# Normalized x written straight to its kept place by VectorE, and TensorE's first stage unrolled

## The chip, the cores and the metric

One core of a Trainium2 chip. The metric is the device time of one execution in microseconds (us). Engines: TensorE (PE), VectorE (DVE), ScalarE (ACT), GpSimd (POOL), and SyncE (SP), whose queue issues nearly all loads and stores.

## The reference

Two batches of x, each 2048 rows of 512 in float32, go through one conditioned attention block with 16 heads of 32:

```python
xn = _layernorm(x, norm_scale, norm_bias)
q = xn @ Wq + bq;  k = xn @ Wk + bk;  v = xn @ Wv + bv
k = jnp.where(mask, -jnp.inf, k);  v = jnp.where(mask, 0.0, v)
q = softmax(q, over the 32 of a head);  k = softmax(k, over the 2048 rows)
attn = jnp.einsum('bhse,bhsd->bhed', k, v)
y = jnp.einsum('bhtd,bhed->bhte', q, attn)          # back to rows of 512
scale, shift = split(silu(emb) @ film_emb_W + film_emb_b)
h = _layernorm(y, film_norm_scale, film_norm_bias) * (1 + scale) + shift
out = x + silu(h) @ film_out_W + film_out_b
```

## The kernel before

Every matmul with 512 columns is made of three, on a high and a low part of each operand (`three`, L1026: high with high, then low weights with high, then high with low). ScalarE rounds to the high part, VectorE or GpSimd subtracts to get the low part. Work goes by tiles of 128 rows, 16 per batch.

Each batch has three stages.

The first goes tile by tile. VectorE takes mean and variance (`stats`, L678), GpSimd makes 1/sqrt of the variance (`rstd_x`, L350), and VectorE normalizes (`normalize`, L685) in place in `xs`, a buffer of two tiles. TensorE transposes the tile (`transpose_z`, by the helper at L1034), ScalarE and VectorE split it into `zT_high` (L487) and `zT_low` (L690), and TensorE projects k and q (`project_k`, `project_q`, L1028 to L1030). VectorE takes k out with a running maximum over k (L696, L706) and q out with its maximum per head (L712, L715); GpSimd subtracts that (`q_shift`, L355), ScalarE takes exp (`exp_q`, L497) into the one buffer `es` (`exp_q` in the rows), VectorE sums it per head and inverts (L719, L723), GpSimd scales (`q_norm`, L360), TensorE transposes it (`transpose_e`, L1034) and ScalarE keeps that in `eq` (`eT_keep`, L502).

ScalarE also copies each normalized tile from `xs` to `z32`, where all 16 tiles of the batch stay for the second stage. Tiles 0 and 1 of batch 1 are normalized in `z32` itself and need no copy:

```python
def z_keep(i, u):
    act.wait_ge(z_ready, n0 + i + 1)
    a.activation(z32[:, i, :], xs[:, u, :], ACT.Copy).then_inc(z_kept, 1)
```

The second stage (Gram) multiplies the normalized tiles with exp(k), tile after tile; the third multiplies with the attention matrix, normalizes y, applies silu and the output projection, and adds x. The end of batch 0's third stage overlaps with the first tiles of batch 1.

`z32` serves as scratch too, where tiles of z are not yet or no longer needed: nb times Wk in tiles 4 to 7, bias rows in 8 and 9, and in the third stage y, silu, x plus bias and the output in 4 to 9, 14 and 15. This is why ScalarE, ahead of copies in batch 1, waits until the third stage of batch 0 has used and stored these tiles.

The order of the work is written out by hand for each engine, with semaphores between engines; each engine runs its own list in order. The first stage's middle is a loop on the chip (`Fori`, two tiles per turn) on each engine; on TensorE it covers tiles 4 to 13 (L1128), on VectorE and ScalarE it starts at tile 4 or 6. In batch 0 the steps ahead of the loops also prepare the weights: on ScalarE `high_parts("k")`, `high_parts("q")` and, behind the step for tile 3, `high_parts("o")` (L472); GpSimd subtracts for the low parts of Wo (`w_low_parts`, L334), two ahead of `q_norm(2)` and `q_shift(3)`, two behind the rstd of tile 6. VectorE, just ahead of its loop, splits the conditioning vector (128 x 16) in three short operations (L830, L832, L835).

On SyncE, `load_p1` loads the next tile of x into `xs`; it waits for the transposes of the tile that lies there (`t_done`) and for its copy (`z_kept`). At the end of batch 0, `next_zT` (L638) takes the transposed first tiles of batch 1 out in two halves, the first of which signals `z_kept`, so that its count comes out right.

Of the kernel before, what the change touches and what calls it, by code (L numbers as in the profile page):

```python
# [24 lines left out]
ACT = mybir.ActivationFunctionType  # L25
AX = mybir.AxisListType

P = 128
# [6 lines left out]
def cond_block(nc, x, emb, mask, ns, nb, wq, bq, wk, bk, wv, bv, wf, bf, fs, fb, wo, bo, out):  # L35
    B, SEQ, D = x.shape
    E = emb.shape[1]
    TILES = SEQ // P
    C = D // P
# [9 lines left out]
    with ExitStack() as ctx:  # L49
# [3 lines left out]
        def sem(name):  # L53
            return ctx.enter_context(nc.semaphore(name))
# [7 lines left out]
        z32 = sb("z32", [P, TILES, D])  # L62
# [64 lines left out]
        def y_bank(u):  # L127
# [16 lines left out]
        next_in = [sem("next_x_in_0"), sem("next_x_in_1")]  # L144
        mneg_s, emb_ready, film_row, filmT, film_ready = (
            sem(n) for n in ("mneg_s", "emb_ready", "film_row", "filmT", "film_ready"))
        mv_ready, ve_s, rstd_ready, z_ready, z_kept, te_kept = (
            sem(n) for n in ("mv_ready", "ve_s", "rstd_ready", "z_ready", "z_kept", "te_kept"))
        t_done, zTh_ready, zTl_ready = sem("t_done"), sem("zTh_ready"), sem("zTl_ready")
        k_done, k_evac, kmax_s, q_done, q_evac, qmax_s, qsub_s, eq_ready = (  # L150
            sem(n) for n in ("k_done", "k_evac", "kmax_s", "q_done", "q_evac", "qmax_s", "qsub_s", "eq_ready"))
# [58 lines left out]
        def x_arrived(eng, b, i, u, p4):  # L210
            eng.wait_ge(x_in[u], 16 * (b * LOADS + p4 * TILES // 2 + 1) + 8 * (i - u))

        def z_at(b, i, u):

            return z32[:, i, :] if b and isinstance(i, int) and i < 2 else xs[:, u, :]

# [4 lines left out]
        def _(sp):  # L221
# [18 lines left out]
            for b in range(B):  # L240
                n0 = b * TILES

                def load_p1(i, u):
                    sp.wait_ge(t_done, n0 + i - 1)
                    sp.wait_ge(z_kept, n0 + i - 1)
                    load_x(b, i, u)

                if b == 0:
# [23 lines left out]


                for i in range(2):
                    sp.wait_ge(t_done, n0 + TILES)
                    sp.wait_ge(z_kept, n0 + TILES)
                    load_x(b, i, i)
                if b + 1 < B:

# [168 lines left out]
        def _(act):  # L448
# [32 lines left out]
            for b in range(B):  # L481
# [5 lines left out]
                    a.activation(zT_h[:, u, :, :], PS[:, 4 + u, :].rearrange("p (c t) -> p c t", c=C),  # L487
                                 ACT.Copy).then_inc(zTh_ready, 1)

                def z_keep(i, u):  # L490
                    act.wait_ge(z_ready, n0 + i + 1)
                    a.activation(z32[:, i, :], xs[:, u, :], ACT.Copy).then_inc(z_kept, 1)

                def exp_q(i, u):
                    act.wait_ge(qsub_s, n0 + i + 1)
                    need(act, te_done, n0 + i)
# [7 lines left out]
                if b == 0:  # L504
                    zT_high(0, 0)
                    high_parts("k")
                    z_keep(0, 0)
                    zT_high(1, 1)
                    z_keep(1, 1)
                    high_parts("q")  # L510
                    nb_times("k")
                    nb_times("q")
                    z_keep(2, 0)
                    zT_high(2, 0)
                    nb_times("v")
                    act.wait_ge(emb_in, 16)
                    for batch in range(B):
                        a.activation(emb_g[:, :, batch], emb_s[:, batch, :], ACT.Silu).then_inc(emb_ready, 1)
                    exp_q(0, 0)
                    z_keep(3, 1)  # L520
                else:

                    act.wait_ge(yn_ready, n0)
                    z_keep(2, 0)
                    zT_high(2, 0)
                    exp_q(0, 0)
                    z_keep(3, 1)

                def p1_step(i, u):
                    zT_high(i + 1, 1 - u)  # L530
                    if b == 0 and isinstance(i, int) and i == 2:
                        scale_v()
                    exp_q(i - 1, 1 - u)
                    eT_keep(i - 2, u)
                    z_keep(i + 2, u)

                for i in range(2, 6):
                    if b == 0 and i == 2:
                        act.wait_ge(nbsum_s, C - 1)
                        act.wait_ge(cps_done, 1)  # L540
                    if b and i == 2:
                        act.wait_ge(ts_done, n0)
                    if b and i == 4:
                        act.wait_ge(sl_ready, n0)
                        act.wait_ge(o_ready, n0)
                        for slot in range(2):
                            act.wait_ge(out_st[slot], 8 * n0)
                    p1_step(i, i % 2)
                    if b == 0 and i == 3:
                        high_parts("o")  # L550
# [81 lines left out]
                def next_zT(i):  # L632

                    act.wait_ge(t_done, n0 + TILES + i + 1)

                    for half, signal in enumerate((z_kept, zTh_ready)):
                        cols = slice(half * C // 2, (half + 1) * C // 2)
                        a.activation(zT_h[:, i, cols, :],  # L638
                                     PS[:, 4 + i, half * D // 2:(half + 1) * D // 2].rearrange("p (c t) -> p c t", t=P),
                                     ACT.Copy).then_inc(signal, 1)  # L640

                def silu(i, u):
                    act.wait_ge(ts_done, n0 + i + 1)
# [19 lines left out]
        def _(dve):  # L663
# [6 lines left out]
            def stats(b, i, u):  # L670

                slot = u
                if first_of_next(b, i):
                    dve.wait_ge(next_in[i], 16 * b)
                    slot = 2 + i
                else:
                    x_arrived(dve, b, i, u, False)
                v.bn_stats(bst[:, slot, :], z_at(b, i, u))  # L678
                dve.drain()
                v.bn_aggr(mv[:, slot, :], bst[:, slot, :]).then_inc(mv_ready, 1)  # L680

            def normalize(b, i, u):
                slot = 2 + i if first_of_next(b, i) else u
                dve.wait_ge(rstd_ready, b * TILES + i + 1)
                v.tensor_scalar(z_at(b, i, u), z_at(b, i, u), mv[:, slot, 0:1], rstd[:, slot:slot + 1],  # L685
                                ALU.subtract, ALU.mult).then_inc(z_ready, 1)

            def zT_low(b, i, u):
# [59 lines left out]
            for b in range(B):  # L748
# [58 lines left out]
                if b == 0:  # L807
# [25 lines left out]
                                    ALU.subtract).then_inc(emb_s1, 1)  # L833
                    v.tensor_copy(emb_hl[:, :, 2, :], emb_g[:, :, :]).then_inc(emb_s1, 1)
                    v.tensor_copy(emb_hl[:, :, 3, :], emb_wide[:, :, 0, :]).then_inc(emb_s1, 1)  # L835
                with dve.Fori(2 if b == 0 else 1, TILES // 2 - 1) as pair:
                    for u in range(2):
                        dve_step(pair * 2 + u, u)
# [186 lines left out]
        def _(pe):  # L1025
# [6 lines left out]
            def transposes(bank, src):  # L1032
                for c in range(C):
                    last = nc.tensor.transpose(PS[:, bank, c * P:(c + 1) * P], src[:, c * P:(c + 1) * P], ident[:, :])  # L1034
                return last
# [7 lines left out]
            def transpose_z(b, i, u):  # L1043
                pe.wait_ge(z_ready, b * TILES + i + 1)
                need(pe, zTl_ready, b * TILES + i - 1)
                transposes(4 + u, z_at(b, i, u)).then_inc(t_done, 1)

            pe.wait_ge(ident_s, 2)
            pe.wait_ge(vec01_in, 32)
# [3 lines left out]
            for b in range(B):  # L1053
# [50 lines left out]
                def p1_step(i, u):  # L1104
                    transpose_z(b, i + 1, 1 - u)
                    project_k(i, u)
                    transpose_e(i - 2, u)
                    project_q(i, u)

                for i in range(2, 4):  # L1110
# [14 lines left out]
                    transpose_e(i - 2, i % 2)  # L1125
                    if b == 0 and i == 3:
                        pe.wait_ge(cv_s, 2)
                with pe.Fori(2, TILES // 2 - 1) as pair:  # L1128
                    for u in range(2):
                        p1_step(pair * 2 + u, u)  # L1130
                transpose_z(b, TILES - 1, 1)
                project_k(TILES - 2, 0)
                transpose_e(TILES - 4, 0)
# [181 lines left out]
```

## Time and profile before

| | |
|---|---|
| Median of three runs | 495.73 us (495.09 to 495.98) |
| Profiled execution | 495.95 us, span of the trace 493.9 us |
| TensorE busy | 463.5 us (94%), 2360 matmuls |
| VectorE, GpSimd, ScalarE busy | 336.4 (68%), 279.7 (57%), 231.4 us (47%) |
| Granted TensorE clock, mean | 0.997 of full speed |

All times in the rows count from the start of the span, so 2.05 us lie outside. A busy TensorE is one with matmuls in flight. An engine's idle time matters only where the chain to the end passes through it.

### The profile page before, as it was taken

How to read it: one execution, taken by the hardware profiler on the slowest of the kernel's cores; microseconds unless marked ns; L12 is line 12 of the kernel's file. 1: busy time of each engine (PE TensorE's matmuls, PEld its weight loads, DVE VectorE, ACT ScalarE, POOL GpSimd, SP SyncE). 2: the span in 40 equal slices, each digit the busy share in tenths (PEclk: the TensorE clock that was granted, in tenths of full speed). 3: DMA queues.
4: the chain of work that ended last, by engine and by line, in shares of the span. 5: the costliest groups of instructions: out<-in, count | busy, mean ns of one | idle time of the engine just before them, and what ended most of it. 6: DMA issues, size and time to landing. Idle time of an engine off the chain costs nothing.

```text
span 493.9 us, 7682 instructions
## 1 busy us (share of the span) xinstructions
PE 463.5 (94%) x2360; PEld 378.5 (77%) x2360; DVE 336.4 (68%) x592; ACT 231.4 (47%) x449; POOL 279.7 (57%) x326
## 2 busy tenths in 40 slices
PE   4986999998879999999999999999989999999997
PEld 3765788886757777788888878888867787788885
DVE  5779988886878744555565788888788552555553
ACT  5873333332757642655542443333446752355553
POOL 2466544445578621777793244444377980587772
PEclk9999999999989999999999999999999999999999
DMA  8701111101032310233432111111100000043333
GB/s 255 258 23 43 29 37 42 42 23 46 27 97 84 116 58 1 77 122 130 133 130 94 42 47 39 42 42 42 42 1 1 2 0 1 13 137 127 129 129 106
DMA packets 19395, 34.73 MB, mean 70 GB/s; under 512 B 2572, under 2 KB 2600, under 8 KB 19368
## 3 DMA queue, kind: packets, MB, share of 16 engines
q1 hardware_dynamic: 19352, 34.38, 21.7%
q8 instruction: 15, 0.25, 0.2%
q14 instruction: 12, 0.10, 0.1%
q10 hardware_dynamic: 16, 0.00, 0.0%
HBM read 25.99 MB, written 8.39 MB: 70 GB/s over the span
## 4 chain that ended last, share of the span: by engine, by line
PE 78%; DVE 11%; POOL 4%; ACT 3%; issue 3%; DVEq 1%; DMA 1%; ACTq 0%; POOLq 0%
PE PS L1028 20%; PE PS L1030 20%; PE PS L1029 20%; PE PS L1034 8%; PE PS L1242 5%; PE PS L1193 2%; PE PS L1270 1%; POOL z_low L395 1%; POOL k L401 1%; DVE xs L685 1%; DVE colbuf L706 1%; ACT z L648 1%; DVE colbuf L869 1%; PE PS L1178 1%; PE PS L1180 1%
## 5 line engine op out<-in xcount | busy, mean ns | idle before, releaser
L648 ACT ACTIVATE z<-PS,filmB,filmA 128x128 f32<-128x128 f32 x128 | 48.1, 457 | 67.8 <-PE PS L1034 67.8
L360 POOL TENSOR_TENSOR exp_q<-exp_q,rq 128x512 f32<-128x512 f32 x28 | 29.4, 1050 | 72.1 <-DVE rq L723 72.1
L395 POOL TENSOR_TENSOR z_low<-z,z_high 128x512 fp32r<-128x512 f32 x32 | 44.3, 1390 | 20.1 <-ACT z_high L573 20.1
L497 ACT ACTIVATE exp_q<-eq 128x512 f32<-128x512 f32 (+1 forms) x32 | 20.2, 633 | 75.2 <-PE PS L1034 57.2
L1028 PE MATMUL PS<-Wk_high,zT_high 128*128 128x512 f32 x128 | 53.9, 421 | 0.1
L1028 PE MATMUL PS<-Wo_high,ek_high 128*128 128x512 f32 x128 | 53.0, 414 | 1.0 <-POOL ek_low L421 0.8
L1028 PE MATMUL PS<-Wq_high,zT_high 128*128 128x512 f32 x128 | 52.8, 412 | 0.0
L981 DVE TENSOR_TENSOR z<-PS,z 128x512 f32<-128x512 f32 x32 | 22.1, 691 | 44.5 <-PE PS L1030 44.5
L421 POOL TENSOR_TENSOR ek_low<-z,ek_high 128x512 fp32r<-128x512 f32 x30 | 38.7, 1289 | 24.2 <-ACT ek_high L654 24.1
L1028 PE MATMUL PS<-ek_high,z_high 128*128 128x512 f32 x128 | 51.6, 403 | 0.0
L1030 PE MATMUL PS<-Wk_high,zT_low 128*128 128x512 f32 x128 | 51.0, 398 | 0.0
L1029 PE MATMUL PS<-Wk_low,zT_high 128*128 128x512 f32 x128 | 50.8, 397 | 0.0
L1030 PE MATMUL PS<-ek_high,z_low 128*128 128x512 f32 x128 | 50.6, 396 | 0.0
L1029 PE MATMUL PS<-ek_low,z_high 128*128 128x512 f32 x128 | 50.6, 395 | 0.0
L1030 PE MATMUL PS<-Wo_high,ek_low 128*128 128x512 f32 x128 | 50.3, 393 | 0.0
L1030 PE MATMUL PS<-Wq_high,zT_low 128*128 128x512 f32 x128 | 50.3, 393 | 0.0
L1029 PE MATMUL PS<-Wo_low,ek_high 128*128 128x512 f32 x128 | 50.0, 391 | 0.0
L1029 PE MATMUL PS<-Wq_low,zT_high 128*128 128x512 f32 x128 | 50.0, 390 | 0.0
L429 POOL TENSOR_TENSOR z<-xs,bo_rows 128x512 f32<-128x512 f32 x32 | 41.1, 1288 | 1.7 <-DMA xs<-in_x 1.7
L401 POOL TENSOR_TENSOR k<-k,k_max_rows 128x512 f32<-128x512 f32 x28 | 37.9, 1360 | 7.2 <-ACT k_max_rows L591 7.2
L355 POOL TENSOR_TENSOR eq<-eq,q_max 128x512 f32 (+1 forms) x28 | 29.7, 1059 | 20.5 <-DVE q_max L715 20.5
L487 ACT ACTIVATE zT_high<-PS 128x512 fp32r<-128x512 f32 x30 | 17.9, 596 | 41.2 <-PE PS L1034 41.0
(137 smaller groups left out, 1084.2 us busy)
## 6 DMA issues: line engine op xcount, KB each, us to landing
xs<-in_x SPq DMA_DIRECT2D x62, 256.0 KB, 2.7
out<-z SPq DMA_DIRECT2D x32, 256.0 KB, 2.0
z<-in_L_cond_film_emb_W SPq DMA_DIRECT2D x16, 256.0 KB, 2.8
k<-in_L_cond_Wk SPq DMA_DIRECT2D x4, 256.0 KB, 4.6
k<-in_L_cond_Wq SPq DMA_DIRECT2D x4, 256.0 KB, 6.6
eq<-in_L_cond_Wv SPq DMA_DIRECT2D x1, 1024.0 KB, 8.0
eq<-in_L_cond_film_out_W SPq DMA_DIRECT2D x1, 1024.0 KB, 8.3
z<-in_x SPq DMA_DIRECT2D x2, 256.0 KB, 4.3
```

The lines of the kernel that those rows point to most:

```text
L355: g.tensor_tensor(heads(eq[:, i, :]), heads(eq[:, i, :]), per_head(qm[:, u, :]), ALU.subtract).then_inc(qsub_s, 1)
L360: g.tensor_tensor(heads(es[:, :]), heads(es[:, :]), per_head(rq[:, u, :]), ALU.mult).then_inc(en_ready, 1)
L395: g.tensor_tensor(z_l[:, i % RING, :], z32[:, i, :], z_h[:, i % RING, :].bitcast(F32), ALU.subtract).then_inc(zl_ready, 1)
L401: g.tensor_tensor(k32[:, i, :], k32[:, i, :], M_sb[:, :], ALU.subtract).then_inc(ks_ready, 1)
L421: g.tensor_tensor(ek_l[:, u, :], s32[:, u, :], ek_h[:, u, :].bitcast(F32), ALU.subtract).then_inc(sl_ready, 1)
L429: g.tensor_tensor(xb[:, u, :], xs[:, u, :], bo_b[:, :], ALU.add).then_inc(xb_ready, 1)
L648: a.activation(s32[:, u, c * P:(c + 1) * P], PS[:, 6, c * P:(c + 1) * P], ACT.Silu, bias=filmB[:, c, b:b + 1], scale=filmA[:, c, b:b + 1]) ...
L1028: nc.tensor.matmul(out_ps, lh, rh, start=start, stop=False)
L1029: nc.tensor.matmul(out_ps, lh, rl, start=False, stop=False)
L1030: return nc.tensor.matmul(out_ps, ll, rh, start=False, stop=stop)
L1034: last = nc.tensor.transpose(PS[:, bank, c * P:(c + 1) * P], src[:, c * P:(c + 1) * P], ident[:, :])
L1242: last = nc.tensor.matmul(y_bank(u)[:, j, :], eq[:, i, j * P:(j + 1) * P], R32[:, j, :], start=True, stop=True)
```

## The change

VectorE's `normalize` writes its result to `z32[:, i, :]`, for every tile. `z_keep` and the semaphore `z_kept` are gone, and `next_zT` is one instruction. TensorE transposes from `z32`; since it would need an address that moves with the loop, its part of the first stage is written out tile by tile. SyncE loads the next tile of x once the normalize of the tile in that buffer is done (`z_ready`). The waits on the third stage of batch 0 that stood ahead of ScalarE's copies stand ahead of VectorE's loop in batch 1.

```diff
                 def load_p1(i, u):
-                    sp.wait_ge(t_done, n0 + i - 1)
-                    sp.wait_ge(z_kept, n0 + i - 1)
+                    sp.wait_ge(z_ready, n0 + i - 1)
                     load_x(b, i, u)
...
-                def z_keep(i, u):
-                    act.wait_ge(z_ready, n0 + i + 1)
-                    a.activation(z32[:, i, :], xs[:, u, :], ACT.Copy).then_inc(z_kept, 1)
-
...
                     exp_q(i - 1, 1 - u)
                     eT_keep(i - 2, u)
-                    z_keep(i + 2, u)
 
                 for i in range(2, 6):
-                    if b == 0 and i == 2:
-                        act.wait_ge(nbsum_s, C - 1)
-                        act.wait_ge(cps_done, 1)
-                    if b and i == 2:
-                        act.wait_ge(ts_done, n0)
-                    if b and i == 4:
-                        act.wait_ge(sl_ready, n0)
-                        act.wait_ge(o_ready, n0)
-                        for slot in range(2):
-                            act.wait_ge(out_st[slot], 8 * n0)
                     p1_step(i, i % 2)
...
-                    for half, signal in enumerate((z_kept, zTh_ready)):
-                        cols = slice(half * C // 2, (half + 1) * C // 2)
-                        a.activation(zT_h[:, i, cols, :],
-                                     PS[:, 4 + i, half * D // 2:(half + 1) * D // 2].rearrange("p (c t) -> p c t", t=P),
-                                     ACT.Copy).then_inc(signal, 1)
+                    a.activation(zT_h[:, i, :, :], PS[:, 4 + i, :].rearrange("p (c t) -> p c t", c=C),
+                                 ACT.Copy).then_inc(zTh_ready, 1)
...
-                v.tensor_scalar(z_at(b, i, u), z_at(b, i, u), mv[:, slot, 0:1], rstd[:, slot:slot + 1],
+                v.tensor_scalar(z32[:, i, :], x_at(b, i, u), mv[:, slot, 0:1], rstd[:, slot:slot + 1],
                                 ALU.subtract, ALU.mult).then_inc(z_ready, 1)
...
+                if b:
+
+                    dve.wait_ge(ts_done, n0)
+                    dve.wait_ge(sl_ready, n0)
+                    for slot in range(2):
+                        dve.wait_ge(out_st[slot], 8 * n0)
                 with dve.Fori(2 if b == 0 else 1, TILES // 2 - 1) as pair:
...
-                transposes(4 + u, z_at(b, i, u)).then_inc(t_done, 1)
+                transposes(4 + u, z32[:, i, :]).then_inc(t_done, 1)
...
-                with pe.Fori(2, TILES // 2 - 1) as pair:
-                    for u in range(2):
-                        p1_step(pair * 2 + u, u)
+                for i in range(4, TILES - 2):
+                    p1_step(i, i % 2)
```

ScalarE, batch 0, from the transposed tile 4 to exp of tile 3, ahead of the loop. Before:

```order
L487 ACTIVATE zT_high<-PS 128x512
L497 ACTIVATE exp_q<-eq 128x512
L502 ACTIVATE eq<-PS 128x512
L492 ACTIVATE z<-xs 128x512
L472 ACTIVATE Wo_high<-eq 128x512 x4
L487 ACTIVATE zT_high<-PS 128x512
L497 ACTIVATE exp_q<-eq 128x512
```

The same place in the change (its own line numbers):

```order
L485 ACTIVATE zT_high<-PS 128x512
L491 ACTIVATE exp_q<-eq 128x512
L496 ACTIVATE eq<-PS 128x512
L470 ACTIVATE Wo_high<-eq 128x512 x4
L485 ACTIVATE zT_high<-PS 128x512
L491 ACTIVATE exp_q<-eq 128x512
```

The copy of tile 5 is gone; the four high parts of Wo stand directly behind the kept exp(q).

VectorE, batch 0, from the three short operations into the loop, up to k of the loop's first tile (`emb_high_low` is the split conditioning vector). Before:

```order
L830 CAST emb_high_low<-emb_g 128x8x2
L832 TENSOR_TENSOR emb_high_low<-emb_g,emb_high_low 128x8x2
L834 CAST emb_high_low<-emb_g 128x8x2
L835 CAST emb_high_low<-emb_zero 128x8x2
L836 UNCONDITIONAL_BRANCH
L836 ISA
L678 BN_STATS bn_parts<-xs 128x6
L680 BN_AGGR mean_var<-bn_parts 128x2
L690 TENSOR_TENSOR zT_low<-PS,zT_high 128x512
L684 REGISTER_ALU
L685 TENSOR_SCALAR xs<-xs,mean_var,rstd 128x512
```

And in the change:

```order
L804 CAST emb_high_low<-emb_g 128x8x2
L806 TENSOR_TENSOR emb_high_low<-emb_g,emb_high_low 128x8x2
L808 CAST emb_high_low<-emb_g 128x8x2
L809 CAST emb_high_low<-emb_zero 128x8x2
L816 UNCONDITIONAL_BRANCH
L816 ISA
L652 BN_STATS bn_parts<-xs 128x6
L654 BN_AGGR mean_var<-bn_parts 128x2
L664 TENSOR_TENSOR zT_low<-PS,zT_high 128x512
L658 REGISTER_ALU
L659 ISA
L659 TENSOR_SCALAR z<-xs,mean_var,rstd 128x512
```

The order is the same; the normalize writes `z`, and one register instruction (ISA) is added ahead of it for the address.

## Rows read from the trace of the kernel before

**Rows 1.** The page: busy time per engine, and the chain's shares by engine.
```profile
PE 463.5 (94%) x2360; PEld 378.5 (77%) x2360; DVE 336.4 (68%) x592; ACT 231.4 (47%) x449; POOL 279.7 (57%) x326
...
PE 78%; DVE 11%; POOL 4%; ACT 3%; issue 3%; DVEq 1%; DMA 1%; ACTq 0%; POOLq 0%
```
**Rows 2.** Busy by stretch: window, length, engines with counts, clock, DMA share, GB/s.
```profile
54.00:118.00 64.00, 64.00 (x319) 52.76 (x318) 53.06 (x101) 23.36 (x42) 28.58 (x41) 1.00 0.11 33
201.00:250.00 49.00, 49.00 (x289) 42.29 (x288) 28.02 (x51) 24.82 (x59) 39.80 (x50) 1.00 0.38 124
300.00:358.00 58.00, 58.00 (x291) 47.88 (x290) 48.08 (x91) 20.80 (x39) 24.49 (x34) 1.00 0.13 41
```
**Rows 3.** TensorE's waits, 30 to 54 us: total, times, longest.
```profile
PE PS L1034 <- DVE xs L685: 3.7, 3, 2.0
```
**Rows 4.** Timeline, ScalarE: start, length, operation, count, [idle before <- releaser].
```profile
42.08 0.58 ACT L502 ACTIVATE eq<-PS 128x512 f32<-128x512 f32 x1
43.43 0.63 ACT L492 ACTIVATE z<-xs 128x512 f32<-128x512 f32 x1 [0.77 <-DVE xs L685]
43.97 2.18 ACT L472 ACTIVATE Wo_high<-eq 128x512 fp32r<-128x512 f32 x4
```
**Rows 5.** Timeline, GpSimd, the same stretch.
```profile
44.66 2.98 POOL L334 TENSOR_TENSOR Wo_low<-eq,Wo_high 128x512 fp32r<-128x512 f32 x2 [3.08 <-ACT Wo_high L472]
47.59 1.05 POOL L360 TENSOR_TENSOR exp_q<-exp_q,rq 128x512 f32<-128x512 f32 x1
48.60 1.07 POOL L355 TENSOR_TENSOR eq<-eq,q_max 128x512 f32<-128x512 f32 x1
```
**Rows 6.** Timeline, TensorE: transposes of exp(q) of tile 2, of tile 6.
```profile
48.77 0.65 PE L1034 MATMUL PS<-ident,exp_q 128*128 128x128 f32 x4 [1.91 <-POOL exp_q L360]
...
53.03 0.66 PE L1034 MATMUL PS<-ident,xs 128*128 128x128 f32 x4 [0.86 <-DVE xs L685]
```
**Rows 7.** Timeline, VectorE, from normalize of tile 5 to that of tile 6.
```profile
42.86 0.54 DVE L685 TENSOR_SCALAR xs<-xs,mean_var,rstd 128x512 f32<-128x512 f32 x1
...
45.16 0.24 DVE L723 RECIPROCAL rq<-q_sum 128x16 f32<-128x16 f32 x1
...
46.67 1.00 DVE L830 CAST emb_high_low<-emb_g 128x16 fp32r<-128x16 f32 x1
...
47.71 0.97 DVE L832 TENSOR_TENSOR emb_high_low<-emb_g,emb_high_low 128x16 fp32r<-128x16 f32 x1
...
48.67 1.02 DVE L835 CAST emb_high_low<-emb_zero 128x16 fp32r<-128x16 f32 x1
49.61 0.68 DVE L678 BATCH_NORM_STATS2 bn_parts<-xs 128x6 f32<-128x512 f32 x1
...
51.48 1.49 DVE L685 TENSOR_SCALAR xs<-xs,mean_var,rstd 128x512 f32<-128x512 f32 x1 [0.35 <-POOL rstd L350]
```
**Rows 8.** Groups by line: ScalarE's copies; busy us, mean ns | idle before.
```profile
L492 ACT ACTIVATE z<-xs 128x512 f32 (+1 forms) x30 | 18.7, 624 | 5.2 <-DVE xs L685 5.1
```
**Rows 9.** Timelines of SyncE's queue (last stores) and VectorE, batch 1.
```profile
263.71 6.26 SPq L289 DMA_DIRECT2D out<-z  x2
...
277.33 0.69 DVE L678 BATCH_NORM_STATS2 bn_parts<-xs 128x6 f32<-128x512 f32 x1
```
**Rows 10.** Timelines of SyncE's queue, VectorE and TensorE in the prologue.
```profile
6.68 0.70 SPq L239 DMA_DIRECT2D z<-in_L_cond_bq  x1
10.92 1.32 SPq L223 DMA_DIRECT2D xs<-in_x  x2
...
12.48 2.74 DVE L732 SCALAR_TENSOR_TENSOR Wq_low<-k,vec_c,Wq_high 128x512 fp32r<-128x512 f32 x4 [0.23 <-ACT Wq_high L468]
...
14.72 0.39 PE L1028 MATMUL PS<-Wq_high,zT_high 128*128 128x512 f32 x1
```
**Rows 11.** The page: DMA queues (packets, MB) and loads (count, KB, us to landing).
```profile
q8 instruction: 15, 0.25, 0.2%
...
xs<-in_x SPq DMA_DIRECT2D x62, 256.0 KB, 2.7
```

More of the change, by code:

```diff
@@ L146, in cond_block @@
             sem(n) for n in ("mneg_s", "emb_ready", "film_row", "filmT", "film_ready"))
-        mv_ready, ve_s, rstd_ready, z_ready, z_kept, te_kept = (
-            sem(n) for n in ("mv_ready", "ve_s", "rstd_ready", "z_ready", "z_kept", "te_kept"))
+        mv_ready, ve_s, rstd_ready, z_ready, te_kept = (
+            sem(n) for n in ("mv_ready", "ve_s", "rstd_ready", "z_ready", "te_kept"))
         t_done, zTh_ready, zTl_ready = sem("t_done"), sem("zTh_ready"), sem("zTl_ready")
@@ L211, in x_arrived, with x_at @@
             eng.wait_ge(x_in[u], 16 * (b * LOADS + p4 * TILES // 2 + 1) + 8 * (i - u))
-        def z_at(b, i, u):
+        def x_at(b, i, u):
             return z32[:, i, :] if b and isinstance(i, int) and i < 2 else xs[:, u, :]
@@ L274, in _ @@
                 for i in range(2):
-                    sp.wait_ge(t_done, n0 + TILES)
-                    sp.wait_ge(z_kept, n0 + TILES)
+                    sp.wait_ge(z_ready, n0 + TILES)
                     load_x(b, i, i)
@@ L506, in _ @@
                     high_parts("k")
-                    z_keep(0, 0)
                     zT_high(1, 1)
-                    z_keep(1, 1)
                     high_parts("q")
@@ L512, in _ @@
                     nb_times("q")
-                    z_keep(2, 0)
                     zT_high(2, 0)
@@ L519, in _ @@
                     exp_q(0, 0)
-                    z_keep(3, 1)
                 else:
                     act.wait_ge(yn_ready, n0)
-                    z_keep(2, 0)
                     zT_high(2, 0)
                     exp_q(0, 0)
-                    z_keep(3, 1)
                 def p1_step(i, u):
@@ L677, in stats @@
                     x_arrived(dve, b, i, u, False)
-                v.bn_stats(bst[:, slot, :], z_at(b, i, u))
+                v.bn_stats(bst[:, slot, :], x_at(b, i, u))
                 dve.drain()
```

## Prediction, written before the changed kernel ran

> **What bounds the kernel now.** I read the chain that ended last first: TensorE carries 78% of the span, VectorE 11%, ScalarE 3% [rows 1]. So a copy that leaves ScalarE is worth only what TensorE waits for because of it. Next the busy times by stretch: in the loop part of the first stage TensorE is busy 64.00 us of 64.00 in batch 0 and 58.00 of 58.00 in batch 1, and in the straight code of the last stage 49.00 of 49.00 [rows 2]. Whatever the copies cost there is covered. Then TensorE's waits in the one stretch of the first stage with holes, 30 to 54 us of batch 0, ahead of the loop: 3.7 us for a normalized tile [rows 3], and waits for a normalized exp(q) beside it. In the timelines of that stretch [rows 4 to 7] the reader is to follow one chain across four engines.
>
> ScalarE finishes an `eT_keep` that began at 42.08, then waits 0.77 us inside `z_keep(5)` for VectorE's normalize of tile 5, copies, and only at 43.97 starts `high_parts("o")` [rows 4]. GpSimd's Wo_low starts 0.69 us behind that, at 44.66, and from there GpSimd works without a break until 49.67: two Wo_low, `q_norm(2)`, `q_shift(3)` [rows 5]. TensorE's transposes of exp(q) of tile 2 waited 1.91 us for that `q_norm(2)` [rows 6]. Over the same time VectorE has three operations on 16 columns, which take 1.00, 0.97 and 1.02 us, and each ends within 0.05 us of the GpSimd operation beside it: 47.67 against 47.64, 48.68 against 48.64, 49.69 against 49.67 [rows 5, 7]. They are waiting for GpSimd, not computing. Only then come `stats(6)` at 49.61, normalize of tile 6 at 51.48 and TensorE's transposes of it at 53.03 [rows 6, 7]. Behind these TensorE is not short of work in the stage's loop, so a shift at 53.03 is a shift of all that follows.
>
> **The change part by part.** *The copies.* ScalarE loses 30 of them, 18.7 us of work at 624 ns [rows 8]. All but one lie in stretches where TensorE is full or waits for something else: worth nothing. The cover is TensorE's own dense work; without it each would cost one copy.
>
> *The one that counts is `z_keep(5)`.* Without it `high_parts("o")` starts one instruction behind `eT_keep`. That step is 43.97 - 43.43 = 0.54 us, so 42.08 + 0.54 = 42.62, which is 1.35 us earlier [rows 4]. Wo_low follows 0.69 us later, at 43.31. VectorE's normalize of tile 5 (42.86 to 43.40) is under way then [rows 7], so I add 0.1. The two Wo_low take 2.98 us [rows 5], with the same operations of VectorE across them as before. They end at 46.4. `q_norm(2)` has had its input since 45.16 + 0.24 = 45.40 [rows 7] and now runs 46.4 to 47.45. TensorE's transposes of exp(q) come at 47.5 in place of 48.77: 1.3 us.
>
> That is not what reaches the end, since the transposes at 53.03 wait for VectorE. There the first small operation still starts at 46.67, behind `q_max(3)`, and now ends with `q_norm(2)` at about 47.5. The second ends with `q_shift(3)`, which starts as soon as `q_norm(2)` is over: 47.5 + 1.07 = 48.6. The last finds GpSimd idle, because the next thing GpSimd has to do (rstd of tile 6) waits for `stats(6)`. With 0.2 us for what is left, `stats(6)` starts at 48.8: 0.8 us before 49.61. From there to normalize of tile 6 the path is unchanged, 51.48 - 49.61 = 1.87 us, and that normalize meets the other two Wo_low as before (1.49 us instead of the 0.54 of tile 5). So the transposes at 53.03 come 0.8 us earlier. Bounds: 0 if all three small operations go on waiting a full GpSimd operation each; 1.35 if VectorE gains all that ScalarE gained. I take 0.8, which the rows give step by step.
>
> *VectorE writes z32 and no longer xs.* Same operation, same shape. In the loop the destination now has an address that moves, which adds one register instruction per tile. VectorE is busy 53.06 of 64.00 us in the loop [rows 2], so it has 11 us over 10 tiles to spare. Bounds 0 and 0; it would cost its own length only where VectorE is what TensorE waits for, and that is one tile (6) of those in the loop.
>
> *The wait moved to VectorE in batch 1* (last transposes of y, last low parts, last stores, all of batch 0). Behind it would queue all of VectorE's first stage, and TensorE behind that. The last store is issued by 263.71 + 6.26 = 269.97; VectorE reaches the place at 277.33 [rows 9]. Covered by 7.4 us less the store's landing; without that cover it would cost whatever is missing.
>
> *Loads of x wait for z_ready alone.* In the prologue the loads of tiles 2 and 3 went out at 10.92, behind the first copies; now they follow the loads of Wq and bq, the last of which was issued at 6.68 + 0.70 = 7.38 [rows 10]. So they and the loads behind them come up to 3.5 us earlier, while Wq is still on its way. Lower bound nothing, and no gain, because VectorE reaches those tiles in its own order. Upper bound: Wq late by the whole 3.5 us, less the 1.1 us that ScalarE saves on two copies (two steps of 0.54) ahead of `high_parts("q")`, less the 1.55 us by which the first low part (12.48 + 2.74 / 4 = 13.17) is ahead of TensorE's first use of Wq at 14.72 [rows 10]: 0.85. I take nothing, since what was issued first has so far a queue in front of it, not behind it.
>
> *TensorE's stage unrolled.* Loop: 319 matmuls on record in 64.00 us without a hole; straight code: 289 in 49.00 without a hole [rows 2]. No gap to remove; I take nothing. The Trainium skill, page "Runtime: NRT & Kernel Launch", section "Instruction fetch mechanics", says that a taken branch to code outside the fetched window stalls the engine, which is why full unrolling is preferred; by that rule the unrolling would be a gain of its own, but no row here shows such a stall in the loop.
>
> *`next_zT` in one piece.* It saves less than one ScalarE step of 0.54 us, twice at most, where TensorE still has output projections to do. Nothing.
>
> Sum: 0.8 us. The profiled execution took 495.95 us (span 493.9, and 2.05 around it), so 495.15 for its like; it stood 0.22 above the median of 495.73, and against that median I say 494.9.
>
> **The rivals.** *The gain is given back* (20%): VectorE's small operations find a GpSimd operation at each step whatever the start, the transposes at 53.03 stay, time 495.7. For it: three of three did so before. Against: in the new order GpSimd runs dry after `q_shift(3)`.
>
> *GpSimd gets in front of normalize of tile 5* (10%): slower. Wo_low moves to 43.31 and that normalize starts at 42.86: 0.45 us between them. If Wo_low came first, the normalize would take about the 1.49 us of 51.48 instead of 0.54 and pass on 0.95 to TensorE's transposes of tile 5, to `q_max(3)` and to the small operations behind it. Then nothing of Wo_low's advance is left at VectorE and the end moves by up to +0.9: 496.6. It decides when `high_parts("o")` starts before 42.86 - 0.69 = 42.17, which the `eT_keep` at 42.08 ahead of it nearly forbids [rows 4, 7]. The Trainium skill, page "SBUF — State Buffer", section "SBUF: two separate sides", calls the port that VectorE and GpSimd share an exclusive lock, which the first to start holds for the whole instruction; the trace agrees (1.00 us for 16 columns).
>
> *Unrolled code is not fetched in time* (7%): slower. The profile has 15 instruction packets on one queue and 2360 matmuls executed [rows 1, 11]. 16 steps of 32 matmuls, 512, now stand in code of their own beside the 1848 there were, so about 4 packets more. If TensorE waited for each as long as a load of x takes to land, 2.7 us [rows 11], that is 10.8 us and a time of 505.7; with a quarter of it exposed, 497.6. It decides if fetching falls behind at all. Against it: straight code at the same rate shows no hole [rows 2].
>
> *The loop cost something that no row shows* (5%): 20 steps in two batches at 0.1 us each would be 2 us on top of 0.8, 492.9. Against it: no hole in 64.00 us.
>
> **How the numbers follow.** The main case, a gain of 0.4 to 1.35, has the remaining 58%. The three runs before lie 0.89 us apart, and 0.2% is 1 us, about what a measurement of this kernel can tell from no change. With 0.8 in the middle, 30 of the 58 stay within 0.2% and 28 pass it. Faster: 28 + 5 = 33%. Same: 30 + 20 + half of the lock's 10 = 55%. Slower: the fetch's 7 and the lock's other 5, where scatter comes on top, = 12%. The main case's own range is 494.0 to 495.7 (495.73 less 1.35 and 0.4, with up to 0.4 of scatter at each end). The range for all is 493.9 to 496.6: it leaves out the hidden loop cost and the fetch, takes in the lock, and of the late Wq what is left beside the gain (495.73 - 0.8 + 0.85 = 495.8).
>
> **What would show it.** Right: `high_parts("o")` at about 42.6; Wo_low near 43.4; the transposes of exp(q) of tile 2 near 47.5; only two of the three small operations near 1 us; normalize of tile 6 near 50.7; every later stage as long as before; no hole in the loop stretch. Wrong: normalize of tile 5 longer than 0.6 us; a wait of VectorE for stores near 277; holes in the unrolled stretch; ScalarE waiting for a load ahead of `high_parts("q")`.

## The result and the profile after

| | before | after |
|---|---|---|
| Median (lowest to highest) | 495.86 us (495.09 to 496.89, 8 runs) | 494.05 us (492.79 to 494.46, 8 runs) |
| Profiled execution, span | 495.95 us, 493.9 us | 492.79 us, 491.0 us |
| Granted TensorE clock, mean | 0.997 | 0.997 |

The ratio is 0.9966, 95% interval 0.9957 to 0.9976: faster by 1.2 to 2.1 us. The forecast was 494.9 in a range of 493.9 to 496.6, so the time lies inside and on the forecast's side, but the gain is about twice the 0.8 that the sum gave, and "within 0.2%" had been held likelier than "faster".

The page of the changed kernel, against [rows 1, 11]:

```profile
PE 463.1 (94%) x2360; PEld 378.5 (77%) x2360; DVE 334.8 (68%) x592; ACT 215.2 (44%) x417; POOL 280.3 (57%) x326
...
q8 instruction: 19, 0.31, 0.3%
...
PE 77%; DVE 10%; POOL 5%; ACT 3%; issue 3%; DVEq 1%; DMA 1%; ACTq 0%; POOLq 0%
```

ScalarE is 16.2 us less busy, and the end came under 3 us earlier in this execution. Where it came from is read by comparing the starts of the same instructions in both traces (gain = before less after, us):

| Place | before | after | gain |
|---|---|---|---|
| eight short matmuls (L1122, after L1102) | 39.90 | 39.82 | 0.08 |
| transposes of tile 6 | 53.03 | 51.87 | 1.16 |
| transposes of the maxima over k, end of the first stage | 119.71 | 118.58 | 1.13 |
| second wait for a film row | 139.34 | 138.22 | 1.12 |
| transposes of exp(q) of tile 14 | 144.59 | 141.86 | 2.73 |
| transposes at the seam to batch 1 | 253.18 | 250.46 | 2.72 |
| last z of the third stage | 490.37 | 487.54 | 2.83 |

So between these two executions there are two gains and little else: 1.08 us between 39.9 and 53, and 1.61 us between 139 and 145. The execution after is the fastest of its eight runs: the medians differ by 1.8 us and not by 3. The first gain is the forecast chain. Its timeline after, ScalarE first, then GpSimd, VectorE and TensorE (start, length, operation, count, [idle before <- releaser]), against [rows 4 to 7]:

```profile
42.00 0.58 ACT L496 ACTIVATE eq<-PS 128x512 f32<-128x512 f32 x1
42.48 2.18 ACT L470 ACTIVATE Wo_high<-eq 128x512 fp32r<-128x512 f32 x4
```
```profile
43.18 3.14 POOL L332 TENSOR_TENSOR Wo_low<-eq,Wo_high 128x512 fp32r<-128x512 f32 x2 [1.67 <-ACT Wo_high L470]
46.27 1.05 POOL L358 TENSOR_TENSOR exp_q<-exp_q,rq 128x512 f32<-128x512 f32 x1
47.28 1.05 POOL L353 TENSOR_TENSOR eq<-eq,q_max 128x512 f32<-128x512 f32 x1
```
```profile
42.78 0.54 DVE L659 TENSOR_SCALAR z<-xs,mean_var,rstd 128x512 f32<-128x512 f32 x1
...
44.49 0.68 DVE L680 TENSOR_TENSOR colbuf<-colbuf,k 128x512 f32<-128x512 f32 x1
...
46.60 0.76 DVE L804 CAST emb_high_low<-emb_g 128x16 fp32r<-128x16 f32 x1
...
47.39 0.98 DVE L806 TENSOR_TENSOR emb_high_low<-emb_g,emb_high_low 128x16 fp32r<-128x16 f32 x1
...
48.36 0.17 DVE L809 CAST emb_high_low<-emb_zero 128x16 fp32r<-128x16 f32 x1
48.44 0.69 DVE L652 BATCH_NORM_STATS2 bn_parts<-xs 128x6 f32<-128x512 f32 x1
...
50.44 1.38 DVE L659 TENSOR_SCALAR z<-xs,mean_var,rstd 128x512 f32 x1 [0.48 <-POOL rstd L348]
```
```profile
39.82 1.05 PE L1102 MATMUL PS<-ones,k 128*128 128x1 f32 x8
...
48.22 0.60 PE L1014 MATMUL PS<-ident,exp_q 128*128 128x128 f32 x4
```

The high parts of Wo start at 42.48 (43.97 before), Wo_low at 43.18, and of the three short VectorE operations only two still end with a GpSimd operation (47.36 against 47.32, 48.37 against 48.33). The third takes 0.17 us where it took 1.02. The statistics of tile 6 start at 48.44 instead of 49.61.

The second gain has its place in batch 0's second stage, which the prediction did not look at. There TensorE also multiplies the conditioning vector by the film weights (the film rows, L1178 and L1180 before) and waits for VectorE to make the low parts of these weights. Granted clock in two windows, before and then after (window, length, busy of PE, PEld, DVE, ACT, POOL with counts, clock, DMA share, GB/s):

```profile
45.00:50.00 5.00, 3.09 (x17) 2.31 (x16) 4.87 (x10) 1.93 (x5) 4.67 (x4) 1.00 0.17 52
140.00:145.00 5.00, 5.00 (x19) 3.63 (x17) 2.88 (x5) 1.82 (x4) 2.22 (x2) 0.66 0.54 155
```
```profile
45.00:50.00 5.00, 5.00 (x19) 4.01 (x18) 4.75 (x12) 1.23 (x3) 3.80 (x5) 0.69 0.09 33
140.00:145.00 5.00, 5.00 (x25) 3.84 (x25) 3.26 (x6) 3.78 (x8) 3.69 (x3) 1.00 0.37 118
```

And TensorE's timeline there, before and then after:

```profile
139.34 0.40 PE L1178 MATMUL PS<-zT_high,emb_high_low 128*4 128x512 f32 x1 [2.99 <-DVE zT_low L873]
...
142.03 0.63 PE L1029 MATMUL PS<-ek_low,z_high 128*128 128x512 f32 x1
...
144.59 0.60 PE L1034 MATMUL PS<-ident,exp_q 128*128 128x128 f32 x4
```
```profile
131.88 0.39 PE L1157 MATMUL PS<-zT_high,emb_high_low 128*4 128x512 f32 x1 [1.29 <-DVE zT_low L853]
...
138.22 0.39 PE L1157 MATMUL PS<-zT_high,emb_high_low 128*4 128x512 f32 x1 [2.96 <-DVE zT_low L853]
...
141.86 0.60 PE L1014 MATMUL PS<-ident,exp_q 128*128 128x128 f32 x4
```

TensorE waits for the film rows as long as before, 1.29 and 2.96 us (before 1.29 and 2.99). But before, the clock then drops to the level of 1.2 GHz, from about 141 to 144 us: matmuls of 512 columns take 0.63 us instead of 0.39, and the stretch up to the next transposes takes 144.59 - 139.34 = 5.25 us. After, it takes 3.64 us. In the changed kernel a half clock shows at 45 to 48 instead: before, TensorE worked there at full clock until 46.87 and then waited [rows 6]; now it works through at half clock and reaches the transposes of exp(q) of tile 2 without a wait, at 48.22. This is hidden, since tile 6 waits for VectorE all the same (0.31 us ahead of 51.87). The Trainium skill, page "TensorE: Matmul & The Clock Gate", section "Part 1: The HAM clock gate", says of a kernel's start that the same kernel runs a different number of matmuls at the lower level from run to run. In mid-kernel two traces of the changed kernel agree: the level falls at the fourth matmul behind the transposes of tile 5 in one (44.57) and at the second in the other (43.50).

### The profile page after: what moved, and what is told of

Its sections match the earlier page's. It is cut to its first block, busy times and chain, and to the rows that moved or that the text cites. A ratio compares the mean times of both kernels' runs of the same rounds, so it can differ in the third digit from the quotient of the medians.

```text
span 491.0 us, 7564 instructions
## 1 busy us (share of the span) xinstructions
PE 463.1 (94%) x2360; PEld 378.5 (77%) x2360; DVE 334.8 (68%) x592; ACT 215.2 (44%) x417; POOL 280.3 (57%) x326
## 4 chain that ended last, share of the span: by engine, by line
PE 77%; DVE 10%; POOL 5%; ACT 3%; issue 3%; DVEq 1%; DMA 1%; ACTq 0%; POOLq 0%
PE PS L1008 20%; PE PS L1010 20%; PE PS L1009 19%; PE PS L1014 8%; PE PS L1221 5%; PE PS L1172 2%; PE PS L1249 1%; DVE z L659 1%; ACT z L622 1%; POOL z_low L393 1%; POOL k L399 1%; DVE colbuf L680 1%; POOL ek_low L419 1%; DVE colbuf L849 1%; PE PS L1157 1%
## 5 line engine op out<-in xcount | busy, mean ns | idle before, releaser
L1014 PE MATMUL PS<-ident,z 128*128 128x128 f32 x256 | 39.5, 278 | 8.6 <-DVE z L659 5.0
L1014 PEld LDWEIGHTS PS<-ident,z 128*128 128x128 f32 x256 | 31.5, 142 | 18.6 <-DVE z L659 7.1
```

## The experiments

The first theory was that the place of the copy of tile 5, ahead of the high parts of Wo, makes the whole gain. Its rivals were the unrolling, the other 29 copies with the earlier loads, and plain scatter. The second theory, formed on these runs, was that part of the gain is the half clock behind the film rows.

**Noise and the single copy.** Four kernels ran on one chip, beside the kernel before. First that kernel itself, unchanged.

> The kernel before, unchanged, for the spread and the granted clock of each of its runs. Theory 1 (1.15 us of the gain are one chain through ScalarE, GpSimd and VectorE in batch 0, the rest is a matter of where TensorE's clock is granted at half): a ratio of 1.000 within its interval, times about 495 to 497, and runs with a mean clock near 0.997 whose half-clock stretch lies behind TensorE's wait for the film rows near 140 us. Theory 2 (the clock plays no part): ratio 1.000 too, and no relation of a run's time to its clock.

Measured: 495.66 us (494.8 to 496.3, 11 runs), ratio 1.0001 (0.9992 to 1.0010). So 0.1% can be told apart here. Its trace repeats the film stretch: 139.41 to 144.66, 5.25 us.

The kernel before with one instruction's place changed: all 30 copies stay, but in batch 0 the copy of tile 5 goes behind the high parts of Wo.

```diff
                     eT_keep(i - 2, u)
+                    if b == 0 and isinstance(i, int) and i == 3:
+                        high_parts("o")
                     z_keep(i + 2, u)
...
                     p1_step(i, i % 2)
-                    if b == 0 and i == 3:
-                        high_parts("o")
```

> The kernel before with one thing moved: in batch 0 the copy of tile 5 stands behind the four high parts of Wo instead of ahead of them. All 30 copies, the loop on TensorE and the loads stay. Theory 1: it has the whole gain of the chain, transposes of tile 6 near 51.9 instead of 53.03, time 1.15 us under before (ratio 0.9977). Rival (the copies as such, or the unrolled stage, bring the gain): ratio 1.000. Second rival (the moved copy delays the load of tile 7 or its own successors): slower than before by up to 0.6 us.

Measured: 494.21 us (492.9 to 494.84, 8 runs), ratio 0.9968 (0.9955 to 0.9980), which is the whole gain of the change with 30 copies, the loop and the old load order kept. TensorE's timeline, the maximum over k, and the second Wo_low here and in the trace of after:

```profile
38.92 1.05 PE L1122 MATMUL PS<-ones,k 128*128 128x1 f32 x8
...
47.25 0.60 PE L1034 MATMUL PS<-ident,exp_q 128*128 128x128 f32 x4
...
51.49 0.66 PE L1034 MATMUL PS<-ident,xs 128*128 128x128 f32 x4 [0.89 <-DVE xs L685]
```
```profile
43.58 1.76 DVE L706 TENSOR_TENSOR colbuf<-colbuf,k 128x512 f32<-128x512 f32 x1
```
```profile
43.52 1.28 POOL L334 TENSOR_TENSOR Wo_low<-eq,Wo_high 128x512 fp32r<-128x512 f32 x1
```
```profile
44.43 1.88 POOL L332 TENSOR_TENSOR Wo_low<-eq,Wo_high 128x512 fp32r<-128x512 f32 x1
```

From the short matmuls to tile 6 this trace takes 51.49 - 38.92 = 12.57 us, against 13.13 before and 12.05 after. The 0.5 between is one collision: the running maximum over k, 0.68 us in the trace of after, here takes 1.76, beside the second Wo_low. In both traces that Wo_low starts some 0.06 us ahead of the maximum (43.52 against 43.58 here, 44.43 against 44.49 after). Here it keeps a length of 1.28 us and the maximum is held up; after, the Wo_low takes 1.88 and the maximum keeps its 0.68. What decides between the two is not shown. The film stretch of this trace, 137.85 to 143.09, still has the half clock (5.24 us). Its short matmuls start 0.98 us earlier than before (38.92 against 39.90), though the edit touches nothing ahead of them; in the thirteen traces that start lies between 38.92 and 39.98, so up to 1 us of a single execution is settled before the chain begins.

The unrolling alone, in the kernel before:

```diff
-                with pe.Fori(2, TILES // 2 - 1) as pair:
-                    for u in range(2):
-                        p1_step(pair * 2 + u, u)
+                for i in range(4, TILES - 2):
+                    p1_step(i, i % 2)
```

> The kernel before with one thing changed: TensorE's first stage is written out tile by tile; the copies stay on ScalarE and TensorE reads xs. Theory 1: same time, ratio 1.000, 19 instruction packets instead of 15, no hole in the loop stretch. Rival (the loop cost what no row shows): 0.6 us under before or more, ratio 0.9988 or less.

Measured: 495.79 us (494.75 to 497.3, 12 runs), ratio 1.0003 (0.9992 to 1.0015). The trace shows TensorE busy 63.50 of 63.50 us from 54 to 117.5 and 57.00 of 57.00 from 300 to 357, with 19 instruction packets where there were 15. Unrolling cost nothing and gave nothing, as far as 0.15% can be seen.

The change with the one copy put back ahead of the high parts of Wo (what it writes is overwritten later):

```diff
                     if b == 0 and i == 3:
+                        act.wait_ge(z_ready, n0 + 6)
+                        a.activation(z_h[:, 0, :], z32[:, 5, :], ACT.Copy)
                         high_parts("o")
```

> The changed kernel with one copy of 128 x 512 put back on ScalarE at the old place of the copy of tile 5 in batch 0 (it waits for the normalize of tile 5, reads z32 and writes a buffer that nothing reads at that time; the result is the same). Theory 1: the chain's gain is gone, the transposes of tile 6 are back near 53.0, time 1.15 us over the changed kernel, about 495.2, ratio to before 0.9987. Rival (all copies share the gain): about 494.1, ratio 0.9966.

Measured: 495.65 us (494.23 to 496.84, 12 runs), ratio 0.9994 (0.9982 to 1.0005). One copy gives the gain back, with 29 others gone. The chain is the old one:

```profile
39.98 1.05 PE L1104 MATMUL PS<-ones,k 128*128 128x1 f32 x8
...
48.78 0.66 PE L1016 MATMUL PS<-ident,exp_q 128*128 128x128 f32 x4 [1.83 <-POOL exp_q L358]
...
53.17 0.66 PE L1016 MATMUL PS<-ident,z 128*128 128x128 f32 x4 [0.97 <-DVE z L661]
```

It is 13.19 us from the short matmuls to tile 6, and the film stretch took its long form again (139.51 to 144.75, 5.24 us). These four settle the place. They leave open why 0.55 to 1.08 us on the chain gave 1.6 to 1.8.

**The half clock.** On the next chip, TensorE was kept at work through the two waits for film rows, by matmuls into an unused bank whose results nobody reads. In the kernel before:

```diff
                     gram(i)
+                    if b == 0 and i in (1, 2):
+                        pe.wait_ge(te_kept, TILES - 2)
+                        for _ in range(5 if i == 1 else 12):
+                            nc.tensor.matmul(PS[:, 7, :], Wh["q"][:, 0, 0:P], Wh["q"][:, 0, :], start=True, stop=True)
```

> The kernel before, with 17 matmuls whose result nobody reads put into TensorE's two waits for the film rows in batch 0 (5 into the wait of 1.3 us, 12 into that of 3.0 us, near 132 and 137 us). The first runs showed TensorE at half clock for about 3.4 us right behind these waits, which made the work there 1.6 us longer. Theory 1 (chain 1.15 us, the rest of the gain is how much of such a stretch falls on work that counts): no half clock near 140, 1.2 to 1.6 us under before, ratio 0.997. Theory 2 (the clock plays no part in the time): ratio 1.000. If the filling itself gets in the way: slower by up to 0.5 us.

Measured: 493.95 us (493.52 to 494.65, 7 runs), ratio 0.9968 (0.9956 to 0.9980): as much as the change itself, with nothing but idle matmuls added. The row behind the wait and the next transposes, and the window:

```profile
138.62 0.40 PE L1178 MATMUL PS<-zT_high,emb_high_low 128*4 128x512 f32 x1 [0.32 <-DVE zT_low L873]
...
142.29 0.60 PE L1034 MATMUL PS<-ident,exp_q 128*128 128x128 f32 x4
```
```profile
140.00:145.00 5.00, 5.00 (x25) 3.94 (x24) 4.51 (x6) 3.99 (x8) 3.23 (x3) 1.00 0.39 120
```

The stretch takes 3.67 us instead of 5.25, at full clock. The same lines in the changed kernel:

> The changed kernel with the same 17 matmuls in the same waits. Theory 1: faster than the changed kernel by what half clock costs it near 140 (0.6 to 1.2 us), and 1.15 us under the filled kernel before, since only the chain is left: ratio to before 0.994 to 0.995. Theory 2: ratio 0.9966 as without the filling.

Measured: 493.02 us (492.67 to 493.42, 5 runs), ratio 0.9944 (0.9930 to 0.9959). With the film stretch filled in both, the change is worth 0.9944 / 0.9968 = 0.9976, or 1.2 us (0.9 by the medians). With the two intervals taken together that is 0.2 to 2.1, so it holds the forecast 0.8. Its trace has 12.58 us from the short matmuls to tile 6, with the collision of the kernel with the moved copy:

```profile
43.93 1.76 DVE L680 TENSOR_TENSOR colbuf<-colbuf,k 128x512 f32<-128x512 f32 x1
```

To see whether the half clock at 45 us costs the changed kernel anything, seven more idle matmuls ahead of the transposes of tile 5:

```diff
                         pe.wait_ge(cv_s, 2)
+                        for _ in range(7):
+                            nc.tensor.matmul(PS[:, 5, :], Wh["q"][:, 0, 0:P], Wh["q"][:, 0, :], start=True, stop=True)
```

> As the filled changed kernel, with 7 more such matmuls in TensorE's wait of 2 us for the normalize of tile 5 in batch 0 (near 41.5 us), behind which the trace of the changed kernel shows 3 us at half clock. That stretch lies under a wait for VectorE, so theory 1 expects the same time as with the one filling (within 0.3 us), only without half clock near 45. Rival (half clock near 45 counts too): faster by up to 1.4 us more. If 7 are too many: slower by up to 0.5 us.

Measured: 493.07 us (492.69 to 493.62, 5 runs), ratio 0.9948 (0.9933 to 0.9963). The clock is 1.00 from 45 to 50, the transposes of exp(q) of tile 2 come 7.80 us behind the short matmuls (39.16 to 46.96) instead of 8.40, and the end does not move: those of tile 6 then wait 1.36 us for VectorE. Last on this chip, the changed kernel unaltered.

> The changed kernel, unchanged, for a second trace and more runs with their clocks. Expected 494.0, ratio 0.9966 within 0.001; theory 1 expects that a trace with a total near 494 shows half clock near 140, where the first one, at 492.79 us, showed none.

Measured: 493.5 us (492.25 to 496.09, 12 runs), ratio 0.9961 (0.9945 to 0.9976). The profiled run (492.29) again escapes the half clock in the film stretch (137.59 to 141.30, 3.71 us) and again takes 12.05 us on the chain (39.20 to 51.25). It does not bear on what was expected of a run near 494 us. Filling is worth 0.9983 on it by the ratios (0.8 us; 0.5 by the medians), against 0.9968 (1.6 us; 1.9) on the kernel before. Each of these has an uncertainty of some 0.6 to 1 us, so the split is rough: of the 1.9 us on this chip, about 1.2 is the chain and about 0.7 is half clock that some runs of the changed kernel escape.

The mean granted clock, which is on record for every run, bears this out. In the traces a mean of 0.996 or 0.997 goes with one stretch of half clock, and 0.993 with two, near 45 us and behind the film rows. On this chip the kernel before took 495.69 us at 0.993 (median of 12 runs), the changed kernel 494.47 at 0.992 or 0.993 (6 runs); the one run of each at 1.00 took 494.51 and 493.21. At the same clock the change is thus worth 1.2 to 1.3 us. What the median gains beyond that comes with five runs of the changed kernel at 0.997, which took 492.25 to 493.16 us, against 495.98 to 496.24 in five of the kernel before. In the traces at 0.997 the one stretch lies behind the film rows in the kernel before, and near 45 us, where it is hidden, in the changed kernel. Where it lies in the runs without a trace is not shown, and the run at 1.00 is not the fastest, so the clock is not all of the scatter.

**Another way to the same chain.** If GpSimd's Wo_low is what the chain waits for, it can be moved out instead: in the steps for tiles 5 and 6, not 3 and 4. In the kernel before, with all copies:

```diff
-                    if b == 0 and 3 <= i < 5:
-                        w_low_parts("o", 2 * C, (i - 3) * C // 2)
+                    if b == 0 and 5 <= i < 7:
+                        w_low_parts("o", 2 * C, (i - 5) * C // 2)
```

> The kernel before, with GpSimd's four low parts of Wo moved two tiles later (behind the rstd of tiles 7 and 8 instead of 5 and 6), where they no longer lie ahead of q_norm(2) and q_shift(3); all copies stay. Theory 1 (the copy of tile 5 costs time only because it holds back Wo, and through it the operations of GpSimd that VectorE and TensorE wait for): the transposes of exp(q) of tile 2 follow k of tile 4 without a wait, the normalize of tile 6 takes 0.55 us instead of 1.49, the transposes of tile 6 come 2 to 3 us earlier, and the whole is 2 to 3 us under before, more than the change gains, though no copy is removed. Rival (the four low parts cost the same wherever they stand): ratio 1.000, with the normalize or the maximum of two later tiles at 1.4 to 1.8 us and TensorE waiting there.

Measured on a third chip: 492.24 us (492.0 to 495.3, 7 runs), ratio 0.9947 (0.9927 to 0.9967), which lies below the 0.9966 of the change but is not clear of it. VectorE, then TensorE:

```profile
46.67 0.15 DVE L830 CAST emb_high_low<-emb_g 128x16 fp32r<-128x16 f32 x1
...
49.84 0.55 DVE L685 TENSOR_SCALAR xs<-xs,mean_var,rstd 128x512 f32<-128x512 f32 x1 [0.36 <-POOL rstd L350]
...
55.66 1.51 DVE L685 TENSOR_SCALAR xs<-xs,mean_var,rstd 128x512 f32<-128x512 f32 x1 [0.51 <-POOL rstd L350]
```
```profile
46.70 0.62 PE L1034 MATMUL PS<-ident,exp_q 128*128 128x128 f32 x4
...
50.44 0.66 PE L1034 MATMUL PS<-ident,xs 128*128 128x128 f32 x4 [0.38 <-DVE xs L685]
```

Tile 6 is reached 2.59 us earlier than before (50.44). The two later Wo_low lengthen two later normalizes (1.51 us at 55.66 and 1.50 at 62.44, where that of tile 6 now takes 0.55), and the way from there to the end of the first stage takes 0.8 us longer (67.47 against 66.68), so 1.80 stays. The profiled run, 494.04 us, has a span of 491.9 us, 2.0 less than before, and its trace still has half clock in the film stretch (0.66 from 137 to 142). Five of the other six runs lie 0.8 to 2.0 us lower. Their mean clocks of 0.996 and 0.997 are close to that of the profiled run, so they had half clock too; where it lay no trace shows.

The same move in the changed kernel, and with the film waits filled as well:

> The changed kernel with the same move. Theory 1: the copies are worth nothing once Wo is out of the way, so the same time as the kernel before with the move, within 0.5 us (half clock may differ), and 1 to 2 us under the changed kernel. Rival (the copies' removal has a worth of its own): 1 us or more under the kernel before with the move.

> The changed kernel with the low parts of Wo later and the 17 idle matmuls in the waits for the film rows. Theory 1: both gains add up, 491 to 492 us, ratio 0.991 to 0.9925, the fastest of all. If the later low parts hold something else back: no faster than with the filling alone, 493.0.

Measured: 493.87 us (491.88 to 495.95, 8 runs), ratio 0.9967 (0.9948 to 0.9985), and with the fill 492.92 us (491.89 to 493.65, 6 runs), ratio 0.9944 (0.9929 to 0.9960). Both missed what was expected: the move adds nothing to the changed kernel. The trace of the first, TensorE and windows:

```profile
47.94 0.60 PE L1014 MATMUL PS<-ident,exp_q 128*128 128x128 f32 x4
...
51.14 0.60 PE L1014 MATMUL PS<-ident,z 128*128 128x128 f32 x4
```
```profile
45.00:50.00 5.00, 5.00 (x20) 3.98 (x19) 4.32 (x12) 1.12 (x2) 2.83 (x4) 0.72 0.05 18
...
140.00:145.00 5.00, 5.00 (x19) 3.64 (x18) 2.38 (x5) 1.44 (x3) 0.73 (x1) 0.66 0.37 108
```

Tile 6 no longer waits for VectorE and is reached 11.60 us behind the short matmuls, against 10.54 in the kernel before with the move, which shows no half clock there. So the half clock near 45, free until now, is what TensorE pays for; in this run it pays in the film stretch as well. With the fill the first remains (clock 0.74 from 45 to 50); the move with the wait ahead of 45 us filled as well was not run. The kernel before with the move, and the changed kernel with the fill, alone or with another edit, end at 0.9944 to 0.9948: below the 0.9961 to 0.9966 of the changed kernel, though the intervals overlap, and not to be told from each other.

## Why the prediction was right, and where it was not

*The copies.* As forecast, 29 of 30 were worth nothing that these runs can tell and the one of tile 5 all: moving that one alone gives 0.9968, putting it back gives 0.9994 (0.9982 to 1.0005).

*The chain.* Its steps came as written: high parts of Wo 42.48 (forecast 42.6), Wo_low 43.18 (near 43.4), two of three short operations ending with a GpSimd operation (0.76 and 0.98 us), normalize of tile 6 at 50.44 (near 50.7). The term was a little small: 1.08 us instead of 0.8 in the traces of the change, because the first short operation ended sooner (47.36, forecast 47.5) and what was left behind the second took 0.07 us where 0.2 had been allowed; where the maximum over k loses to Wo_low it is 0.55. Both lie in the bounds of 0 and 1.35. One step missed its time: exp(q) of tile 2 was transposed at 48.22 and not near 47.5, since TensorE itself was late, at half clock; filled, it came 0.60 sooner behind the short matmuls.

*"Every later stage as long as before" failed.* The stretch behind the film rows was 1.6 us shorter in the traces of the change. The sum had no term for the clock, and the trace of the kernel before had the rows for one: a wait of nearly 3 us and a granted clock of 0.66 from 140 to 145. A TensorE that has long waits in a stretch may pay for it in the next one, and whether it did changed with edits that did not touch the place. That the median of 494.05 still lies in the range, 0.15 us above its lower end, is in part luck: the range was made for the chain, the rivals and scatter. With the two film waits filled, the rest of the change is 0.9976, near the forecast.

*What was costed at nothing.* No hole in the unrolled stretch (64.00 of 64.00 us busy, in the window moved by the gain), no wait of VectorE for stores at the start of batch 1, no normalize of tile 5 made longer (0.54 us). ScalarE did wait 0.44 us for a load ahead of the high parts of Wq, a sign that had been named as wrong; but they start at 11.34, earlier than the 11.73 of before, and the eight short matmuls start 0.08 earlier too.

*The rivals.* The gain was not given back, as the third short operation at 0.17 us shows. GpSimd did not hold up normalize of tile 5, but in three traces it held up the maximum over k, the same mechanism three operations on, and that halves the chain's gain. Fetching of the unrolled code: 19 packets as counted, with no wait. The loop's hidden cost: none that shows, 1.0003 (0.9992 to 1.0015).

What stays open: what decides in which run the half clock falls on which stretch. Of the nine traces without the fill, seven have it behind the film rows, and the two of the changed kernel itself do not. The scatter of its single runs (492.25 to 496.09) goes with their mean clock, but in which of them the film stretch was slow is argued from times and means, not shown in traces. What makes the short matmuls start up to 1 us apart, and which of Wo_low and the maximum over k is held up, is open too. Why the move of Wo_low helps the kernel before and not the changed one is settled for the profiled runs alone.

## What to carry to other kernels

Work taken off a side engine is worth only what the bound engine waits for through it: look for the one instruction of the 30 that has a waiting chain behind it, and try moving it before rewriting the rest. Where the bound engine waits for a few us, read the granted clock of the windows behind them as well, and price it as its own term. Independent work put into such a wait (here 17 matmuls whose results are thrown away) can be worth as much as the edit itself.

## What the runs showed of the hardware

- The half clock behind waits of 1.29 and 2.99 us cost 1.6 us, came or stayed away with edits that did not touch the place, and went with 17 idle matmuls in the waits.
- A VectorE operation on 128x512 that takes 0.68 us took 1.76 to 1.79 beside GpSimd's second Wo_low in three traces; in two others it kept its 0.68 and the Wo_low took 1.88 us instead of 1.27 to 1.30. Which of the two is held up decides 0.5 us of the chain. The Trainium skill, page "SBUF — State Buffer", section "SBUF: two separate sides", calls the shared port a lock that the first to start holds. That one is held up and the other is not agrees with the five traces; that it is the later one does not show in the recorded starts, since the Wo_low starts 0.05 to 0.07 us ahead in all five.
